# Attention with group norm: first tile of maxima ahead of the unit's values, output projection in sixths, half transpositions later in the queue

### What is the reference?

```python
x_norm = group_norm32(x, gamma, beta)            # x: (16, 512, 32, 32) float32
qkv = einsum('oc,bchw->bohw', w_qkv, x_norm) + b_qkv
q, k, v = split(qkv, 3, axis=1)                  # 8 heads, d = 64, n = 1024
attn = softmax(einsum('bhdn,bhdm->bhnm', q, k) * d ** -0.5, axis=-1)
out = einsum('bhnm,bhdm->bhdn', attn, v)
return x + einsum('oc,bchw->bohw', w_proj, out) + b_proj
```

### What was edited?

In even steps from 8 on, `max_tile` of the first tile is issued before `unit_values` and not after it. The output projection of half an image tile, 12 matmuls, is cut in six parts of two and not three of four, and the parts are placed anew: steps 9 and 13 have two matmuls before the first tile and two between the tiles. The half transpositions of half 0, which occur after the last pair of each image and after pair 62, are issued in steps 4 and 5 and not in 0 and 1, except in the last round. The second half of one normalisation goes from step 14 to 13.

```diff
-        OT_AT, HALF_OT_AT = (7, 8), ((0, 1), (7, 8))
-        Y_LEAD = {9: ((0, 2),), 11: ((1, 0),), 13: ((1, 2),)}
-        Y_PARTS = {7: ((0, 0),), 8: ((0, 1),), 12: ((1, 1),)}
+        OT_AT, HALF_OT_AT = (7, 8), ((4, 5), (7, 8))
+        Y_LEAD = {9: ((0, 4),), 11: ((1, 0), (1, 1)), 13: ((1, 4),)}
+        Y_PARTS = {7: ((0, 0), (0, 1)), 8: ((0, 2), (0, 3)), 9: ((0, 5),), 12: ((1, 2), (1, 3)), 13: ((1, 5),)}
...
-        XS_AT = (((0, 5), (0, 5)), ((1, 5), (1, 5)), ((1, 12), (1, 14)), ((2, 5), (2, 5)))
+        XS_AT = (((0, 5), (0, 5)), ((1, 5), (1, 5)), ((1, 12), (1, 13)), ((2, 5), (2, 5)))
...
+        def half_ot_at(g, half):
+            return HALF_OT_AT[half] if g < LAST or half else (0, 1)
...
-                    if g > 0 and halved(g - 1) and t in HALF_OT_AT[half] and (g, half) != (ALL_PAIRS, 1):
-                        transpose_half(g - 1, HALF_OT_AT[half].index(t), half)
+                    if g > 0 and halved(g - 1) and t in half_ot_at(g, half) and (g, half) != (ALL_PAIRS, 1):
+                        transpose_half(g - 1, half_ot_at(g, half).index(t), half)
...
-                    elif part == 2:
+                    elif part == 4:
                         wait(pe, *placed(PAIRS * b - 1, half))
-                    project_out(b - 1, 2 * p + half, part, G[1])
+                    project_out(b - 1, 2 * p + half, part, G[1], parts=6)
...
-                if t % 2 == 0 and in_units(n - TURNED):
+                late_unit = t % 2 == 0 and in_units(n - TURNED)
+                if late_unit and t not in MAX_TILES:
                     unit_values(n - TURNED)
...
                     max_tile(g + 1, i, M)
+                if late_unit and t in MAX_TILES:
+                    unit_values(n - TURNED)
```

More of the change, by code:

```diff
@@ L613, in unit_values, with project_out @@
                 mm.then_inc(f_pv, 1)
-            def project_out(b, i, part, bank, parts=3):
+            def project_out(b, i, part, bank, parts):
                 t, half = i // 2, i % 2
```

### What did one profiled run look like?

One profiled execution on the slowest core, in us unless ns is written; L12 is line 12 of the kernel. 1 busy time (PEld: TensorE's weight loads), 2 busy tenths in 40 slices (PEclk: granted clock), 3 DMA queues, 4 the chain that ended last, 5 costly groups with the idle time before them and its releaser, 6 DMA issues.

```text
span 3402.1 us, 101092 instructions
## 1 busy us (share of the span) xinstructions
PE 3281.0 (96%) x40728; PEld 2034.6 (60%) x40728; DVE 2277.1 (67%) x4066; ACT 2751.1 (81%) x4094; POOL 2543.7 (75%) x2235
## 2 busy tenths in 40 slices
PE   2899999999999999999999999999999999999998
PEld 1455666666666666666665666666666665666665
DVE  7666766767667676766767767676766767666664
ACT  4688888888888888888888888788888888788786
POOL 5477777777777777777777777777777777777776
PEclk6999999999999999999999999999999999999999
DMA  3477887888888797887888888788788888777786
GB/s 105 92 148 135 159 158 152 158 157 159 146 163 158 146 168 147 158 156 154 162 150 163 148 161 161 146 165 151 154 161 152 161 152 162 148 146 148 136 152 130
DMA packets 1343506, 512.66 MB, mean 151 GB/s; under 512 B 1242432, under 2 KB 1291584, under 8 KB 1343040
## 3 DMA queue, kind: packets, MB, share of 16 engines
q1 hardware_dynamic: 1343040, 506.19, 78.6%
HBM read 69.74 MB, written 33.55 MB: 30 GB/s over the span
## 4 chain that ended last, share of the span: by engine, by line
PE 83%; DVE 6%; POOL 4%; ACT 2%; issue 2%; DMA 2%; SPq 1%; DVEq 0%; ACTq 0%; POOLq 0%
PE G L494 15%; PE F L573 12%; PE G L622 9%; PE G L524 8%; PE M L536 7%; PE O L579 6%; PE O L581 6%; PE O L580 6%; PE S L553 6%; PE S L554 6%; DVE mx L1062 2%; POOL flo L1412 2%; POOL plo L1405 2%; DMA qk<-mxs 1%; ACT fhi L869 1%
## 5 line engine op out<-in xcount | busy, mean ns | idle before, releaser
L1412 POOL TENSOR_TENSOR flo<-f,fhi 128x512 f16<-128x512 f32 x1024 | 1172.2, 1166 | 442.3 <-ACT f L871 412.9
L1405 POOL TENSOR_TENSOR plo<-p,phi 128x512 f16<-128x512 f32 x1024 | 1198.6, 1171 | 373.0 <-ACT p L860 370.4
L1052 DVE TENSOR_REDUCE fmx<-F 128x1 f32<-128x1024 f32 x512 | 626.8, 1224 | 559.5 <-PE F L573 559.5
L1062 DVE TENSOR_REDUCE mx<-M 128x1 f32<-128x512 f32 x1016 | 700.0, 689 | 434.3 <-PE M L536 433.0
L860 ACT ACTIVATE phi<-S 128x512 f16<-128x512 f32 x1024 | 623.7, 609 | 445.8 <-PE S L554 445.6
L494 PE MATMUL G<-xh,wT 128*128 128x512 f16 x3072 | 759.2, 380 | 6.5 <-DVE xh L1026 6.5
L860 ACT ACTIVATE p<-S 128x512 f32<-128x512 f32 x1024 | 625.4, 611 | 0.0
L869 ACT ACTIVATE fhi<-F,fbias 128x1024 f16<-128x1024 f32 x512 | 573.1, 1119 | 6.4 <-DVE fbias L1054 5.5
L871 ACT ACTIVATE f<-F,fbias 128x1024 f32<-128x1024 f32 x512 | 577.6, 1128 | 0.0
L573 PE MATMUL F<-qk 128*128 128x512 f16 x2048 | 526.0, 379 | 2.2 <-ACT f L871 2.2
L579 PE MATMUL O<-vb,phi 128*128 128x65 f16 x4096 | 476.9, 194 | 4.0 <-POOL plo L1405 3.0
(11 more groups left out here) (133 smaller groups left out, 5418.3 us busy)
## 6 DMA issues: line engine op xcount, KB each, us to landing
xin<-in_x_dram SPq DMA_DIRECT2D x64, 512.0 KB, 4.2
qk<-qkhi SPq DMA_DIRECT2D x256, 128.0 KB, 3.3
qk<-qkhi SPq DMA_DIRECT2D x512, 64.0 KB, 2.1
yb<-in_x_dram SPq DMA_DIRECT2D x60, 512.0 KB, 3.9
out_dram<-yb SPq DMA_DIRECT2D x60, 512.0 KB, 3.2
qk<-qklo SPq DMA_DIRECT2D x128, 128.0 KB, 3.2
qk<-qklo SPq DMA_DIRECT2D x256, 64.0 KB, 2.4
fhiT<-fhi SPq DMA_TRANSPOSE x512, 3.3
```

What stands on the lines that cost most here:

```text
L1052: nc.vector.tensor_reduce(fmx[:, n % 2:n % 2 + 1], F[:, :], AX.X, ALU.max, negate=True).then_inc(f_max, 1)
L1062: nc.vector.reduce_max(mx2[:, t, half:half + 1], bank[:, :], AX.X).then_inc(reduced, 1)
L1405: nc.gpsimd.tensor_tensor(plo[:, s % 2, :], p32[:, s % 2, :], phi[:, s % 2, :], ALU.subtract).then_inc(plo_done, 1)
L1412: lo = nc.gpsimd.tensor_tensor(flo[:, n % 2, cols], f32[:, cols], fhi[:, n % 2, cols], ALU.subtract)
```

### How fast was the old version?

| | before |
|---|---|
| time, median of 3 (lowest to highest) | 3403.39 us (3402.55 to 3405.98) |
| the profiled execution's own time | 3403.86 us |
| its span in the trace | 3402.1 us |
| TensorE (PE) busy | 3281.0 us, 96% |
| VectorE (DVE) busy | 2277.1 us, 67% |
| ScalarE (ACT) busy | 2751.1 us, 81% |
| GpSimd (POOL) busy | 2543.7 us, 75% |
| granted clock of TensorE, mean | 0.991 |
| the chain that ended last | PE 83%, DVE 6%, POOL 4% |
| TensorE idle before a tile of maxima (L536), waiting for its reduction (L1062) | 21.5 us, 28 times |
| the same, waiting for the queries' transfer (`qk<-qkhi`) | 6.7 us, 7 times |
| TensorE idle before the scores (L553), waiting for the maxima's transfer (`qk<-mxs`) | 2.8 us, 9 times |

### What was expected?

TensorE, busy for 96% of the span, was taken as the bound. Gains of 37 us (images 1 to 15), 6 us (image 0) and 3 us (transfers) sum to 46 us, less 6 us allowance: 3363 us, between 3350 and 3382.

### What happened to the run time?

Change in run time: -0.86%.

The changed kernel takes 3374.31 us (median of 4 runs, 3370.2 to 3376.84) against 3403.94 us before (4 runs, 3402.55 to 3405.98). The ratio is 0.9914, 95% interval 0.9900 to 0.9927: 29.6 us faster. The forecast was 3363 us, 3350 to 3382. The executions that left the two traces differ by more than the medians, 3402.1 against 3368.5 us of span, so what follows from traces adds up to 33.7 us and not to 29.6 us.

What follows compares the result with a forecast made beforehand.

Steps and rivals of the forecast that it cites:

- the one that the forecast named: TensorE, two tiles of a step sharing one bank: the second waits for VectorE's reduction, 1.16 to 1.17 us start to start.
- the sizes for a step: TensorE between the two tiles: about 0.09 us lost in steps 8, 12, 13 and 14, 0.27 us in step 9.
- the earlier first tile: Even steps: reduced once VectorE ends the unit's maximum at 1534.05, done at 1534.74, second tile at 1535.04, 0.3 us slack.
- the count: Images 1 to 15: about 0.63 us gained per pair, 37 us over the 59 pairs that have a successor.
- the allowance: 6 us taken off for steps where VectorE has normalisation or residual work between its two reductions.
- the forecast's own way to slower: VectorE work delays second reductions of steps 8 and 12, shortened leads expose it: 52 us cost against 43, 3412 us; slower 0.04.
- The transfers: Half transpositions leave the queue ahead of maxima and first queries: of waits of 2.8 and 6.7 us, perhaps 3 us go.
- the 6 forecast: Image 0, without projection: steps 8 and 12 gain about 0.7 us each, 6 us in four pairs.

### Why was the prediction nearly right, and which term was mis-sized?

The forecast was 3363 us, between 3350 and 3382, and 3374.3 us were measured: 29.6 us were gained where 40 were forecast. That the total came so near is in part luck, as terms missed both ways. Lengths of steps below are the distances between the first scores matmuls of successive steps on TensorE, means over images 1 to 14, from one execution of each kernel; those two executions differ by 33.7 us.

The main cause of the gain is the one that the forecast named: in steps 7 to 14 two tiles of maxima share a bank, the second cannot start until VectorE has reduced the first, 1.17 us from start to start, and the matmuls between them took less. With more work between the tiles, the distances became 1.32 us (step 9) and 1.81 us (step 12), and TensorE lost nothing there. Where nothing else came in, the sizes for a step were right: 0.28 us gained in step 9 where 0.27 was forecast, 0.09 to 0.10 us in steps 8, 12, 13 and 14 where 0.09 was forecast. With the unit's values alone put back ahead of the first tile in the even steps, the kernel took 3385.0 us, 10.7 us more. Over images 1 to 14 these five steps gained 19.5 of 27.3 us; 0.63 us in each of the 56 pairs would be 35.3 us.

That the earlier first tile would find VectorE busy with the unit's maximum and be reduced right after it, with about 0.3 us left before the second tile, was right in pairs without normalisation or residual work: in one such step 12 the reduction ended 0.39 us before the second tile started.

The step that failed is the count, with the allowance that was to cover it: the forecast took 0.63 us in all 59 pairs of images 1 to 15 and took off 6 us for steps in which VectorE has normalisation or residual work between its reductions. In pairs 1 and 2 of each image, half of all, step 9 did not gain 0.27 us; it became 0.20 us longer, 4.11 us against 3.91. Over the 28 such pairs of images 1 to 14 the difference to the other pairs is 0.48 us each, 13.4 us (28 x 0.48). This was the mechanism of the forecast's own way to slower (VectorE's work keeps the second reduction late and the shorter lead no longer hides it), but in step 9 of half of the pairs and step 13 of a quarter, not in two steps of all.

It was that large because of something that the forecast had not looked at: how long the residual work itself takes. The residual subtraction of the normalised input (`x_lo`, `xh<-xs,xh` in the profile), on VectorE between the two reductions of step 8, reads two tensors in SBUF. Once the first reduction came earlier, it started 0.56 us and no longer 0.99 us into a GpSimd subtraction, and it took 1.14 us and no longer 0.71 us. With it moved behind the second reduction, where it took 0.68 us, step 9 fell to 3.63 us in all pairs and the kernel to 3355.4 us. With it kept between the reductions but started 0.03 us ahead of GpSimd's operation, it took 0.68 us, step 9 was 3.65 us and the kernel took 3359.1 us in one run. So the longer duration is the cause, not the place. It was not the only part: with the order of the even steps put back and the subtraction at 0.72 us again, step 9 was still 4.01 us, since the lead there is 0.43 us shorter than before the change.

This is also why the output projection in sixths brings little: with thirds put back the kernel took 3377.1 us, 2.8 us more, which the intervals do not separate from nothing. Sixths win 0.28 us in step 9 of pairs 0 and 3, and lose 0.14 us in pairs 1 and 2. Step 13 of pair 1, where a normalisation has come in from step 14, became 0.12 us longer (3.91 to 4.03 us) where 0.09 us of gain was forecast; with thirds put back and the normalisation left there it was 3.91 us again, so the loss needs the shorter lead. Step 15 of that pair became 0.22 us shorter (3.11 to 2.89 us), 3 us in all, which the forecast did not have. There TensorE's transposition of the maxima had waited for VectorE, 3.8 us in 16 waits in the whole kernel, and now 0.8 us in 2. No run put the normalisation back alone, so that its move caused this is not shown. Step 12 of pair 0 gained nothing on average, for four of its 14 images took longer, up to 3.64 us; the cause of these stays open.

The transfers were mis-sized the other way. Taking the half transpositions out of the queue ahead of the queries was to save some 3 us. Step 7 of an image's first pair fell from 4.10 to 3.63 us. With the transpositions alone put back it was 4.22 us, images 1 to 14 took 7.5 us more, and the kernel took 3379.5 us, 5.2 us more. TensorE's idle time before a tile of maxima for that transfer, 6.7 us in all before the change, was nearly the full size of the wait, and all of it went. Its waits for the maxima's transfer fell from 2.8 to 1.4 us, and not by the transpositions: with these put back they were 0.5 us. Image 0 gained 3.7 us of the 6 forecast: two of its four pairs gained 0.42 us in step 8 and lost 0.42 us in step 9.

Put back one at a time, the order, the sixths and the transpositions make 18.7 of the 29.6 us (10.7 + 2.8 + 5.2), and 32.5 of the 33.7 us by the spans of the traces (14.4 + 6.9 + 11.2). The medians alone leave some 11 us to no single part.

The Trainium skill, "SBUF — State Buffer", section "Who interferes with whom", states that a VectorE instruction with two SBUF inputs contends with a GpSimd instruction that reads SBUF, that the contention is an exclusive lock, and that issue order decides who blocks. The traces agree: one and the same VectorE operation took 0.71, 1.14 or 0.68 us by its start, and GpSimd's took 1.67 us and not 1.16 us when VectorE came first. The wait was a little shorter than the rest of the other operation: `x_lo` ended 0.55 us after GpSimd's, not its full 0.68 us.

### What carries over to other kernels?

When a change moves a VectorE operation in time, look at what else moves with it, and lay the GpSimd timeline beside it: the subtraction with two SBUF inputs grew by 0.46 us when 0.60 us was left of a running GpSimd operation, and 0.03 us of start decided who paid. A forecast that multiplies a gain per round by the number of rounds needs the rounds sorted first by what extra work stands in the very step; here half of them carried some in step 8. A lead (work ahead of a waiting matmul) hides lateness, and moving part of it behind that matmul pays only where there is no lateness to hide: 0.28 us gained in step 9 of half of the pairs, 0.14 us lost in the other half.

### What did the runs show of the hardware that was not expected?

- VectorE's residual subtraction `x_lo` (128x512, two SBUF inputs) takes 0.68 us when it meets nothing, and ends 0.55 us after a GpSimd subtraction of 1.16 us that was running at its start: it took 0.71 us when started 0.99 us into it, 1.14 us when started 0.56 us into it, and, in step 0 of pair 1 of the changed kernel, 1.27 us when started 0.43 us into it. With 0.06 us left of GpSimd's operation it took 0.68 us.
- Who started first kept its time, either way: VectorE ahead by 0.03 us took its 0.68 us, and GpSimd's operation took 1.67 us and not 1.16 us.
- VectorE's normalisation, one SBUF tensor in and out in float32 (128x512), grows likewise. In step 12 of pair 1 it took 0.54 us before the change, started 0.99 us into GpSimd's operation, and 0.87 us after it, started 0.57 us into it. Before the change, then after it:

```profile
1637.30 0.54 DVE L1020 TENSOR_SCALAR xs<-xin,gn 128x512 f32<-128x512 f32 x1
```

```profile
1620.27 0.87 DVE L1026 TENSOR_SCALAR xs<-xin,gn 128x512 f32<-128x512 f32 x1
```
